# Issuing the attend matmuls of a query tile in one block instead of four quarters

**Profiler page.** The page is one execution under the profiler, slowest core; times in us unless marked ns, Lnnn a source line. Parts: engine busy times, 40 slices in busy tenths (PEclk is TensorE's granted clock), DMA queues, the critical chain, the costliest instruction groups (busy, mean ns, idle before and its releaser), DMA issues. The chain is left out here.

```text
span 3282.4 us, 49153 instructions
## 1 busy us (share of the span) xinstructions
PE 2989.1 (91%) x18838; PEld 1128.4 (34%) x18838; DVE 2140.1 (65%) x3042; ACT 2013.9 (61%) x2973; POOL 1099.1 (33%) x1030
## 2 busy tenths in 40 slices
PE   6876999999999999999995899999997999999475
PEld 3432333333333333333332233333332554545221
DVE  3444888888888889888887333434342455555667
ACT  2224888888888888888885355555554333343153
POOL 5533223332233222333222233333332222222266
PEclk9986999999999999999997899999998999999788
DMA  7541111111111111111110000000000000000011
GB/s 193 173 124 34 31 34 38 38 34 30 32 38 38 29 29 38 38 38 29 29 39 1 1 0 0 0 0 0 0 0 1 1 0 0 0 0 0 0 52 52
DMA packets 59959, 99.67 MB, mean 30 GB/s; under 512 B 22849, under 2 KB 24002, under 8 KB 59906
## 3 DMA queue, kind: packets, MB, share of 16 engines
q1 hardware_dynamic: 48130, 56.99, 6.9%
q0 software_dynamic: 11776, 41.97, 4.4%
HBM read 44.37 MB, written 4.19 MB: 15 GB/s over the span
## 5 line engine op out<-in xcount | busy, mean ns | idle before, releaser
L716 DVE TENSOR_REDUCE nmax<-ring 128x1 f32<-128x1024 f32 x1024 | 1189.1, 1210 | 121.9 <-PE ring L653 120.8
L766 ACT ACTIVATE exps<-ring,nmax 128x1024 f32<-128x1024 f32 x1024 | 1140.2, 1114 | 201.0 <-DVE nmax L716 199.6
L667 PE MATMUL outT<-exps,vz 128*32 128x256 f32 x8192 | 640.7, 391 | 1.6 <-POOL vz L797 1.1
L653 PE MATMUL ring<-k_stack,q_stack 96*128 96x512 f16 x2048 | 618.6, 387 | 20.3 <-DMA k_stack<-split_lo 12.8
L1036 ACT ACTIVATE hid<-hps,b 128x1024 f32<-128x1024 f32 x256 | 285.2, 1114 | 315.4 <-PE hps L963 315.3
L797 POOL TENSOR_TENSOR vz<-v,rz 128x128 f32<-128x128 f32 x257 | 102.5, 399 | 1037.7 <-DVE rz L723 952.8
L667 PEld LDWEIGHTS outT<-exps,vz 128*32 128x32 f32 x8192 | 168.5, 108 | 419.7 <-issue 338.0
L1429 DVE TENSOR_SCALAR a<-sps 128x1024 f32<-128x1024 f32 x128 | 156.1, 1220 | 211.6 <-PE sps L1330 210.0
L1463 ACT ACTIVATE a<-a 128x1024 f32<-128x1024 f32 x128 | 135.3, 1057 | 252.5 <-DVE a L1429 252.5
L984 PE MATMUL yps<-hid,w 128*64 128x512 f32 x1024 | 276.9, 620 | 1.5
L653 PEld LDWEIGHTS ring<-k_stack,q_stack 96*128 96x128 f16 x2048 | 120.5, 98 | 456.9 <-ACT exps L766 314.4
(11 more groups left out here) (238 smaller groups left out, 3645.2 us busy)
## 6 DMA issues: line engine op xcount, KB each, us to landing
q_stack<-split_hi SPq DMA_DIRECT2D x256, 64.0 KB, 2.0
k_stack<-split_hi SPq DMA_DIRECT2D x256, 64.0 KB, 2.0
q_stack<-split_lo SPq DMA_DIRECT2D x128, 64.0 KB, 2.0
k_stack<-split_lo SPq DMA_DIRECT2D x128, 64.0 KB, 2.0
out_h<-h SPq DMA_DIRECT2D x16, 256.0 KB
win<-in_table,idx POOLq DMA_INDIRECT x128, 3.9
w1f<-in_m_w SPq DMA_DIRECT2D x2, 512.0 KB
w<-in_m_w SPq DMA_DIRECT2D x1, 512.0 KB
```

Source lines behind the costliest of these rows:

```text
L653: last = nc.tensor.matmul(tile[:, j * HALF:(j + 1) * HALF], q_st[e.group][:, e.head, e.tile * P:(e.tile + 1) * P], k_st[e.group][:, e.head ...
L667: last = nc.tensor.matmul(outT[h * DH:(h + 1) * DH, quarter], vz[:, e.n % EG, h * DH:(h + 1) * DH], e_sb[:, e.n % EG, h, quarter], start=f ...
L716: nc.vector.tensor_reduce(nmax[:, e.head:e.head + 1], ring[e.slot][:, :], axis=AX.X, op=ALU.max, negate=True).then_inc(max_done.sem, 1)
L766: nc.scalar.activation(e_sb[:, k, e.head, :], tile[:, :], ACT.Exp, bias=nmax[:, e.head:e.head + 1], scale=1.0, accum_out=zsum[:, k, e.head ...
```

**Timings so far.**

| what | value |
|---|---|
| median of 3 runs | 3276.28 us (3274.23 to 3278.04) |
| span of the profiled execution | 3282.4 us |
| PE busy | 2989.1 us (91%) |
| DVE busy | 2140.1 us (65%) |
| ACT busy | 2013.9 us (61%) |
| L716 row maximum, DVE | 1024 x 1210 ns = 1189.1 us; idle before it 121.9 us |
| L766 exponential, ACT | 1024 x 1114 ns = 1140.2 us; idle before it 201.0 us |
| L667 attend, PE | 8192 records, 640.7 us busy |
| L653 scores, PE | 2048 records, first at 284.7 us, last at 1749.2 us |

**Computes.**

```python
scores = jnp.einsum('bhid,bhjd->bhij', q, k) * D ** (-0.5)
attn = jax.nn.softmax(scores, axis=-1)
out = jnp.einsum('bhij,bhid->bhjd', attn, v) * gate
out = out.transpose(0, 2, 1, 3).reshape(B, N, H * D)
return x + out @ W_final.T + b_final
```

**Patch.** Quarters of a query tile are no longer spread over the units. All four come in one block, after the scores of the third unit of four (the fourth in the first query tile of a batch and the tile that ends the batch before). Matmuls, operands, buffers and the order of all else are as they were.

```diff
         k, c = (u - LAG) // HG, (u - LAG) % HG
         if (k, c) in ((0, 0), (TILES, 0)) and (k or has_prev):
             events.append(Event("out", 0 if k else 1))
-        if k in (0, TILES):
-            quarters = {0: (), 1: (), 2: (0, 1), 3: (2, 3)}[c]
-        else:
-            quarters = (c,) if k >= 0 or has_prev else ()
+        burst = 3 if k in (0, TILES) else 2
+        quarters = range(4) if c == burst and (k >= 0 or has_prev) else ()
         events += [Event("av", k % queries, quarter) for quarter in quarters]
```

**Effect.** Slower: a run takes 8.9% more time than it did.

The kernel with blocks of four quarters took 3564.9 us (3558.89 to 3579.11, 4 runs) against 3276.8 us before: a ratio of 1.0886, 95% interval 1.0868 to 1.0905, or 288 us more.

A forecast was written before the change was run, and what follows sets the result against it. The three score slots were to bound attention: sixteen cycles, 89.6 us, plus items, 14.8, give 104 us a batch against 91.5, so 12.5 x 16 = 200 us more. Forecast 3470 us, range 3390 to 3530.

The forecast's parts named there:

- TensorE sets the pace before the change: First attention, kernel before: TensorE busy 83.74 of 85 us at full clock, a unit costing it 1.11 us.
- The block costs 1.86 us instead of 4 x 0.57 = 2.28: TensorE in attention: the first quarter costs 0.57 us and three right behind 0.43 each; no scores are issued meanwhile.
- A cycle of 5.6 us: Four attention units: 3.2 + 0.54 + 1.86 = 5.6 us, where TensorE needed 4.44; sixteen make 89.6 us a batch.
- The slot's turn of 3.2 us: Ring of three score slots: 1.91 us from scores to exponential, 1.11 for the exponential, plus row sum and signal.
- nearly 1 us: VectorE in each cycle of four units: needs only 4.7 us for its maxima and starves for this long.
- The eleven items of preparation and projection add 14.8 us a batch: Three items behind a block add about 2.0 us each, eight partly hidden by the slots' chain 1.1 each.
- The clock stays full: TensorE in attention: full clock noted before the change, the rest called unchanged, and no clock term in the sum.
- The other side: Slots and VectorE's backlog bridge the block; VectorE's work, about 83 us a batch, limits; near 3150 us; chance of faster 0.07.

**Why the prediction was wrong in its size and right in its mechanism.**

The forecast was slower, 3470 us in a range of 3390 to 3530; measured were 3564.9 us, 35 us above the range and 95 above the forecast. The step that failed is a term for TensorE's clock, which the prediction left out of its sum and which came to about 100 us.

**Main cause.** The four quarters of attend matmuls in one block hold TensorE for 1.86 us, and the three PSUM slots for scores can't bridge it. The scores that follow a block start a slot's turn of 3.17 us (scores, row maximum, exponential, release), and the fourth scores from there, which stand ahead of the next block, wait for that slot. The plain cycle of four units (one without an item of preparation or projection) is 0.54 (the fourth scores) + 1.86 + 3.17 = 5.57 us where TensorE's work set 4.44. With the row maximum over half the row the turn was 0.54 us shorter, this cycle was 5.03 us, and the kernel gained 240 us (3564.9 to 3325.2 us), some 137 of them from the shorter cycles and the rest from the clock; the same edit with single quarters gained 34 us. The slots cost 190 of the 292 us by which the stage grew, by the cycles that ran at full clock; the other 102 us are the clock's, below. A fourth slot isn't to be had by adding one: by the Trainium skill, PSUM — Partial Sum Buffer, section "PSUM: the matmul accumulator", PSUM has 16 KiB a partition, and three slots and outT of 1024 f32 each take 4 KiB of it, which is all of it. No run here shows that size or tried another division of it.

**TensorE sets the pace before the change.** Right: with VectorE relieved of some 490 us, the kernel with single quarters gained only 34 us, with TensorE busy 1431.71 of 1434 us.

**The block costs 1.86 us instead of 4 x 0.57 = 2.28.** Right, 1.86 us in the timeline where the clock is full. TensorE's saving is real and useless: in each plain cycle it now waits 1.57 us.

**A cycle of 5.6 us.** Right, 5.57 us. The slot's turn of 3.2 us was put together from 1.91 and 1.11 us, row sum and signal, and measures 3.17. VectorE starves for 0.86 us a cycle, "nearly 1 us".

**The eleven items of preparation and projection add 14.8 us a batch.** Right in sum: the full-clock cycles add up to 103.4 us, 14.3 over sixteen plain ones. Singly not all fit: k, v or xT in the chain of slots added 1.13 us (1.1 said), a projection behind a block 1.84 and the gate there 1.91 us (2.0 said), but v and gate in one cycle added 3.10 us (2.2 said), and around the two late blocks of a batch one q added 0.14 us and q and k together 2.04. That the sum fits so well is in part luck: errors of both signs cancel.

**The clock stays full.** This is the step that failed. The prediction noted the full clock of the kernel before and carried TensorE's durations over, in the words "The rest of the kernel is unchanged" and in a sum with no term for the clock; the term was put at 0 and is about 100 us. Before, TensorE was busy nearly all the time (83.74 of 85 us) and its granted clock was 1.00, the level of 2.4 GHz; now it waits 1.57 us in each plain cycle, and the clock falls to 1.2 GHz again and again: 68 of 253 blocks took 2.6 to 3.6 us instead of 1.93, 91 us over. The block stands in the cycle that sets the pace, so nearly all of such an excess ends up in the kernel's time. With TensorE's wait filled in nine cycles of a batch by matmuls that change nothing, the excess fell to 33 us and the kernel to 3515.3 us, and none of the 142 blocks behind a filled wait was stretched, where 55 of them had been; where the shorter maximum cut the wait to 1.13 us, only the first block of 256 was stretched, before the clock had first risen. The 102 us are what is left of the stage's 292 after the 190 of the slots; the fillers gave back 50 of them, and no run brought back all with the cycles unchanged.

By the Trainium skill, TensorE: Matmul & The Clock Gate, section "A second HAM failure mode: psum-queue depth-cycling", a kernel in which TensorE idles briefly and often between groups of matmuls has its clock swing between the two levels and loses throughput by it. The trace agrees: the stage's mean clock fell from 0.99 to 0.93, with no wait of TensorE for an exponential longer than 1.73 us.

**The other side.** That the slots and VectorE's backlog bridge the block and the kernel ends near 3150 us didn't happen. VectorE's work, put at 83 us a batch, is 1291.76 / 16 = 80.7, and it is not the limit. Even with blocks of two quarters, whose cycle of 4.70 us comes close to TensorE's old 4.44, the kernel took 3302.0 us, 0.7% more than with single quarters.

**What to carry to other kernels.**

Before work of an in-order engine is gathered into a block, add up the turn of the buffers that it feeds. With one buffer fewer than there are units between two blocks, the cycle from block to block is the last unit's fill + the block + the turn of one buffer, unless an engine's own work is longer; here that gave 5.6 us against a measured 5.57. Grain is worth more than the engine's own saving when the engine also feeds the others: single quarters hid in the slack of each unit, pairs cost 0.7%, fours 8.9%. And when a change makes TensorE wait where it didn't, keep a term for its clock: here it came to 102 us beside the 190 us of the slots.

**What the runs showed of the hardware.**

- Waits of TensorE for a slot of at most 1.73 us, one in most cycles of four units, were enough to bring its clock down to 1.2 GHz about four times in a batch of 110 us, each time for long enough to stretch one block; with waits of at most 1.19 us (blocks of four with the maximum over half the row, 310 to 1790 us) or 0.62 us (blocks of two, 310 to 1765 us) the granted clock was 1.00.
- Waiting filled with useless work was faster than waiting: matmuls of a zero tile in TensorE's idle time, many small or few wide ones, made the kernel 23 and 50 us faster than the blocks alone.
- With the many small fillers (1676 records in all) TensorE stood 3.69 us where the loop over the batches turns, released by nothing that the profile shows, and the queue that brings instructions moved 152 packets, nine in each batch of the loop; with 568 filler records the stand was gone (the cycle over the turn is 5.56 us) and the queue moved 33 packets, none of them in the middle batches. So the longer list is fetched again in each turn of the loop; that the stand is the wait for this fetch fits its time, but no run shows it by itself.
